# A second attention's weights in two loads, its preparation and Gram moved, and longer zero rows

**Profile.** One profiled execution on the slowest core, in us unless ns is written; L12 is line 12 of the kernel. 1 busy time (PEld: TensorE's weight loads), 2 busy tenths in 40 slices (PEclk: granted clock), 3 DMA queues, 4 the chain that ended last, 5 costly groups with the idle time before them and its releaser, 6 DMA issues.

```text
span 123.2 us, 3556 instructions; the slowest of 8 cores (119.0 to 123.2 us)
## 1 busy us (share of the span) xinstructions
PE 109.8 (89%) x1505; PEld 83.4 (68%) x1505; DVE 62.2 (50%) x255; ACT 47.0 (38%) x125; POOL 5.9 (5%) x17
## 2 busy tenths in 40 slices
PE   7994899989999998899999999968759999999960
PEld 7883896768777775568989989442346656677830
DVE  2605613403367224831258999999941306753232
ACT  4197212412532123556332001560010325799910
POOL 4000000000310000000000000040000301000000
PEclk9999755555999999999555555556995558999999
DMA  4889999999999940299999999700000000000000
GB/s 102 201 193 295 347 342 344 305 338 320 359 353 317 333 178 0 53 335 317 308 311 317 320 374 424 320 6 5 0 5 0 0 0 5 0 5 0 5 0 16
DMA packets 3815, 22.96 MB, mean 186 GB/s; under 512 B 468, under 2 KB 1074, under 8 KB 1624
## 3 DMA queue, kind: packets, MB, share of 16 engines
q1 hardware_dynamic: 3656, 22.65, 55.8%
q10 hardware_dynamic: 144, 0.09, 0.2%
HBM read 22.68 MB, written 0.05 MB: 185 GB/s over the span
## 4 chain that ended last, share of the span: by engine, by line
PE 63%; DVE 20%; DMA 6%; issue 3%; ACT 3%; SPq 2%; DVEq 0%
PE psum L551 14%; PE psum L527 10%; DMA side<-side_pack 6%; PE psum L533 6%; PE psum L359 6%; DVE second_l L1230 5%; DVE second_l L1237 4%; PE psum L437 3%; DVE second_l L1256 3%; PE psum L444 2%; PE psum L613 2%; DVE second_l L1266 2%; PE psum L632 2%; PE psum L467 1%; PE psum L650 1%
## 5 line engine op out<-in xcount | busy, mean ns | idle before, releaser
L551 PE MATMUL psum<-second_l,hid 128*64 128x192 f32 x192 | 17.3, 330 | 0.5 <-issue 0.5
L794 ACT ACT_TABLE_LOAD x13 | 16.7, 1283 | 1.4 <-PEq L1471 1.2
L359 PE MATMUL psum<-idle 128*64 128x128 bf16 x158 | 15.3, 258 | 1.7 <-ACT std L799 1.7
L1090 DVE STREAM_TRANSPOSE turned<-psum 128x384 f32<-128x384 f32 x16 | 8.6, 567 | 15.1 <-PE psum L533 13.9
L551 PEld LDWEIGHTS psum<-second_l,hid 128*64 128x64 f32 x192 | 13.4, 137 | 3.7 <-issue 2.1
L359 PEld LDWEIGHTS psum<-idle 128*64 128x64 bf16 x158 | 12.7, 135 | 3.6 <-ACT std L799 2.1
L860 ACT ACTIVATE hid<-turned,first_b 128x64 f32<-128x64 f32 x48 | 11.9, 336 | 4.6 <-issue 3.7
L527 PE MATMUL psum<-first_l,xm 128*32 128x192 f32 x256 | 13.3, 354 | 0.1
L527 PEld LDWEIGHTS psum<-first_l,xm 128*32 128x32 f32 x256 | 8.1, 117 | 3.5 <-issue 1.1
L1230 DVE TENSOR_TENSOR second_l<-second_l 128x128 f32<-128x128 f32 (+13 forms) x30 | 8.3, 280 | 0.2
L857 ACT ACTIVATE hid<-turned 128x384 f32<-128x384 f32 x8 | 4.0, 525 | 10.5 <-DVE turned L1090 10.5
(11 more groups left out here) (230 smaller groups left out, 153.9 us busy)
## 6 DMA issues: line engine op xcount, KB each, us to landing
first_l<-w_l SPq DMA_DIRECT2D x8, 1152.0 KB, 17.7
second_l<-w_l SPq DMA_DIRECT2D x8, 1152.0 KB, 19.9
att<-att_pack SPq DMA_DIRECT2D x1, 1478.0 KB, 31.6
second_l<-tok_w SPq DMA_DIRECT2D x2, 288.0 KB, 4.4
second_l<-att_pack SPq DMA_DIRECT2D x1, 439.5 KB
late<-late_consts SPq DMA_DIRECT2D x1, 368.0 KB, 13.5
second_l<-x_pack SPq DMA_DIRECT2D x1, 198.0 KB, 2.8
row<-rows SPq DMA_DIRECT2D x1, 192.0 KB, 7.1
```

The costliest lines, as they stand in the source:

```text
L359: mm(bk[0:64, 384:512], idle[:, 0:64], idle[:], start=True, stop=True)
L551: last = mm(bank[6 + p % 2][64 * a:64 * a + TOK, 0:D], hid[:, (2 * p + a) % HELD, f, :], w[:, a, f, :], start=f == 0, stop=f == FCH - 1)
L794: f(unused[:, loaded[0]:loaded[0] + 1], idle[:, 0:1], func)
L1090: v.transpose(turned[:, e % 2].rearrange("p f (u t) -> p u f t", u=2), bank[e % UP_BANKS][:, 0:2 * UPW].rearrange("p (u f j) -> p u f j", ...
```

**Timings so far.**

| | us |
|---|---|
| time, median of 3 runs | 125.78 (123.81 to 126.11) |
| the profiled execution's own time | 125.07 |
| its span on the slowest core (core 3) | 123.2 |
| spans of cores 0 to 7 | 119.0, 120.9, 120.7, 123.2, 122.2, 121.7, 121.2, 120.2 |
| mean granted TensorE clock, cores 0 to 7 | 0.842, 0.783, 0.843, 0.778, 0.745, 0.745, 0.774, 0.766 |
| core 3, TensorE behind the token products: 18 zero rows, then idle | 1.17, 1.73 |
| busy on core 3: TensorE, VectorE, ScalarE | 109.8, 62.2, 47.0 |
| core 3, share of the chain of waits that ended last: TensorE, VectorE, DMA | 63%, 20%, 6% |
| `att1` in one load of 1478 KB, issue to landing | 31.6 |
| `late` constants, 368 KB, issue to landing | 13.5 |

**Task.**

```python
h = tok(x)                                     # patches -> (32, 16, 192)
h = layernorm(h + attention0(h))               # gated position bias, 12 heads of 16
h = layernorm(h + ffn0(h))                     # 8 experts, top 2, SiLU
h = layernorm(h + attention1(h))
h = layernorm(h + ffn1(h))                     # 8 experts, top 2, exact GELU

# attention1
left, right = shift(x)                         # neighbours in an image
dxprev = 0.5 * (left + right) - x
m = tanh((x + dxprev * time_maa_x) @ maa_w1).reshape(B, T, 5, 32)
mw, mk, mv, mr, mg = einsum('btcd,cde->cbte', m, maa_w2)
xw, xk, xv, xr, xg = (x + dxprev * (time_maa_i + mi) for each i)
r, k, v, g = xr @ Wr, xk @ Wk, xv @ Wv, silu(xg @ Wg)
w = time_decay + tanh(xw @ decay_w1) @ decay_w2
# A: decayed scores from r, k and cumulated -exp(w), masked lower and upper
kn = k / norm(k)
P = eye(T) + exp(clip(softplus(lucid_temp) * (kn @ kn.T), -20, 20))
y = A @ solve(P, v)                            # per image and head, T = 16
return groupnorm(y) * g @ Wo
```

**Modification.** The load of the late constants is cut to the two that the experts need (`iota8`, `join`), and the masks follow behind the first part of `att1`; the constants behind `upper` are no longer loaded. `att1` comes in two loads: the columns up to `maa_w2` on 96 rows, and the rest on 128. Of VectorE's preparation, the scaling of `maa_w1` stays ahead of the join but behind the last addition, and the folding of the values' mean goes behind the copy of the difference in the second attention. There, the Gram products go ahead of the second half of the mix that makes the four remaining offsets. The counts of zero rows change: 18 to 32, 8 to 9 and 6 to 8 around the first attention's start, 8 to 7 ahead of the second, 2 to 3 and 1 to 2 a step in the last steps of the solve, 10 to 13 and 2 to 3 behind it.

```diff
--- before.py
+++ after.py
@@ -46,7 +46,7 @@
 UP_BANKS, HELD = 4, 8
 GROUPS = HH // 2
 SCORE_BANKS, GRAM_FIRST, DECAY_FIRST, APART = slice(0, 3), 2, 5, 256
-WARM = dict(start=44, tok=16, y=18, norm=8, h0t=6, softmax=6, ctx=4, wo=24, x=4, h2=14, h2n=8, xd=8, knx=6, gs=6, ew=8, qk=5, y1=10, y1t=2, h3=10, h3n=5)
+WARM = dict(start=44, tok=16, y=32, norm=9, h0t=8, softmax=6, ctx=4, wo=24, x=4, h2=14, h2n=7, xd=8, knx=6, gs=6, ew=8, qk=5, y1=13, y1t=3, h3=10, h3n=5)
 
 
 def _columns(*spec):
@@ -61,17 +61,18 @@
     ("ident", 128), ("head6", HH), ("quad", 4), ("off_pair", 32), ("one", 1), ("euler", 1), ("rms_eps", 1), ("ln_eps", 1),
     ("fold_eps", 1), ("gn_eps", 1))
 LATE, NLATE = _columns(
-    ("shift", TOK), ("cums", 2 * TOK), ("image", 128), ("lower", 32), ("upper", 32),
-    ("iota8", 8), ("eye16", T), ("join", TOK),
-    ("own_channel", RH), ("to_even", 128), ("to_odd", 128))
+    ("iota8", 8), ("join", TOK), ("shift", TOK), ("cums", 2 * TOK), ("lower", 32), ("upper", 32),
+    ("image", 128), ("eye16", T), ("own_channel", RH), ("to_even", 128), ("to_odd", 128))
+ROUTED, MASKED_TO = LATE["shift"][0], LATE["image"][0]
 ROW, NROW = _columns(("b_proj", D), ("g_out", D), ("ln_gamma", D), ("ln_beta", D))
 SIDE, NSIDE = _columns(("posb", HH * T), ("gru", HH), ("bg", 8), ("gate_b", NEXP), ("ln_w", HC), ("ln_b", HC),
                        ("router", 2 * NEXP), ("gate", 2 * NEXP))
 XP, NXP = _columns(("x", PCH * TOK), ("gin", PCH), ("lucid", HH))
 ATT0, NATT0 = _columns(("wt", 2 * 3 * D), ("wg", 8), ("lora_a", 2 * 3 * RANK), ("wo", 2 * D))
 NEAR = ATT0["wo"][0]
-ATT1, NATT1 = _columns(("maa_w1", 2 * 160), ("maa_w2", 2 * D), ("maa", 12), ("w4", 2 * 4 * D), ("dw1", 2 * 64),
+ATT1, NATT1 = _columns(("maa_w1", 2 * 160), ("maa", 12), ("w4", 2 * 4 * D), ("maa_w2", 2 * D), ("dw1", 2 * 64),
                        ("dw2", D), ("wo", 2 * D))
+CHANNELS = ATT1["maa_w2"][0]
 
 
 def vit_tower(nc, early_consts, late_consts, rows, side_pack, x_pack, tok_w, att0_pack, att1_pack,
@@ -250,14 +251,14 @@
         unused = sb("unused", [128, 16])
         idle = sb("idle", [128, 128], BF16)
 
-        names = """ld_early ld_late ld_row ld_side ld_x ld_tok0 ld_tok1 ld_att0 ld_wo ld_att1 ld_b st_out
+        names = """ld_early ld_late ld_masks ld_mixes ld_row ld_side ld_x ld_tok0 ld_tok1 ld_att0 ld_wo ld_att1 ld_b st_out
             xg_ready xsum_ready tok_ss tok_y y_ready h0_ready gate_w_ready ones_set idle_set zeros_set
             a0_tr h0t_ready a0_low low_ready a0_gate a0_first k1_ready q1_ready v1_ready
             a0_k a0_q a0_v qk_ready gate_in gate_exp
             a0_s s_shift s_exp p_ready a0_pt pt_ready a0_ctx ct_ready a0_wo
             h1_ready x_ready ff_tr xm_ready xr_ready ff_lg lg_read top_in top_exp acc_init
             up_mm turned_ready h_ready gates_ready gates_t b1_tr first_b_ready dn_mm acc_add join_mm
-            h2_ready a1_tr own_ready diff_ready folded maa_tr maa_turned a1_mt mt_ready a1_mm xdx_ready
+            h2_ready a1_tr own_ready diff_ready maa_scaled folded maa_tr maa_turned a1_mt mt_ready a1_mm xdx_ready
             a1_k ksq_ready a1_n2 root_ready kn_ready scale_ready a1_gram gs_ready sys_in sys_exp
             a1_v v_ready parity_ready sys_ready others_set pivot_ready norm_ready
             a1_t1 t1_ready a1_w ew_ready a1_cs cs_ready ex_ready a1_r r_ready a1_g g_ready dk_ready
@@ -335,10 +336,12 @@
                 first_weights(0, p)
                 second_weights(0, p)
                 if p == 0:
-                    sp.dma_start(late[:], late_consts).then_inc(S["ld_late"], 16)
+                    sp.dma_start(late[:, 0:ROUTED], late_consts[:, 0:ROUTED]).then_inc(S["ld_late"], 16)
                     sp.dma_start(second_b[:], b2).then_inc(S["ld_b"], 16)
                     sp.dma_start(b1_rows[:], b1.rearrange("a p (f c) -> (a p f) c", f=FCH)).then_inc(S["ld_b"], 16)
-            sp.dma_start(att1[:], att1_pack).then_inc(S["ld_att1"], 16)
+            sp.dma_start(att1[0:HC, 0:CHANNELS], att1_pack[0:HC, 0:CHANNELS]).then_inc(S["ld_att1"], 16)
+            sp.dma_start(late[:, ROUTED:MASKED_TO], late_consts[:, ROUTED:MASKED_TO]).then_inc(S["ld_masks"], 16)
+            sp.dma_start(att1[:, CHANNELS:NATT1], att1_pack[:, CHANNELS:NATT1]).then_inc(S["ld_mixes"], 16)
 
             sp.wait_ge(S["dn_mm"], EP - 1)
             for p in range(EP):
@@ -597,7 +600,7 @@
                     keep_warm(WARM["h2n"], bank[4])
 
             def attention1():
-                pe.wait_ge(S["folded"], 1)
+                pe.wait_ge(S["ld_masks"], 16)
                 pe.wait_ge(S["h2_ready"], 1)
                 to_channels(h2, bank[0]).then_inc(S["a1_tr"], 1)
 
@@ -661,8 +664,10 @@
                 pe.wait_ge(S["own_ready"], 1)
                 low_mix(bank[7], 128, 160, 0)
                 pe.wait_ge(S["diff_ready"], 1)
+                pe.wait_ge(S["maa_scaled"], 1)
                 low_mix(bank[7], 128, 160, 1).then_inc(S["a1_mt"], 1)
                 own_keys(0)
+                pe.wait_ge(S["ld_mixes"], 16)
                 pe.wait_ge(S["mt_ready"], 1)
                 mixed(bank[2], MIX_ALONE)
                 own_keys(1)
@@ -673,7 +678,6 @@
                 for hh in range(2):
                     last = mm(bank[1][64 * hh:64 * hh + TOK, 0:HH], ksq[:, hh, :], c("head6", HC), start=True, stop=True)
                 last.then_inc(S["a1_n2"], 1)
-                low_mix(bank[6], 0, 128, 1).then_inc(S["a1_mt"], 1)
 
                 pe.wait_ge(S["kn_ready"], 1)
                 for g in range(GROUPS):
@@ -686,7 +690,9 @@
                                           knx[rows, a, hh, t], start=True, stop=True)
                 last.then_inc(S["a1_gram"], 1)
 
+                low_mix(bank[6], 0, 128, 1).then_inc(S["a1_mt"], 1)
                 offsets(bank[7], 2)
+                pe.wait_ge(S["folded"], 1)
                 halves(bank[0], own, 2, True, False)
                 pe.wait_ge(S["mt_ready"], 2)
                 mixed(bank[7], 2)
@@ -746,7 +752,7 @@
                 nc.tensor.transpose(bank[0][0:HC, 0:128], gb, c("ident")).then_inc(S["a1_gbt"], 1)
                 for k in range(9, 12):
                     pe.wait_ge(S["pivot_ready"], k)
-                    stay_warm(2, bank[2])
+                    stay_warm(3, bank[2])
                 pe.wait_ge(S["amt_ready"], 2)
                 mm(bank[5][0:TOK, 0:D], c("ident", TOK)[:, 0:TOK], h2[:], start=True, stop=False)
                 pe.wait_ge(S["gbt_ready"], 1)
@@ -755,7 +761,7 @@
 
                 for k in range(12, T):
                     pe.wait_ge(S["pivot_ready"], k)
-                    stay_warm(1, bank[2])
+                    stay_warm(2 if k < T - 1 else 1, bank[2])
                 pe.wait_ge(S["xt_ready"], 1)
                 solution = xt1.rearrange("p c (b i h) -> p b c i h", b=2, i=2)
                 for h in range(HH):
@@ -1113,9 +1119,9 @@
                     if p >= 2:
                         add(p - 2)
                 add(EP - 2)
+                add(EP - 1)
                 if l == 0:
-                    prepare_attention1()
-                add(EP - 1)
+                    scale_mixes()
                 dve.wait_ge(S["join_mm"], l + 1)
                 joined = bank[6][0:TOK, 0:D]
                 if l == 0:
@@ -1123,13 +1129,18 @@
                 else:
                     layer_norm(joined, final[:], "out_ready")
 
-            def prepare_attention1():
-
-                v.memset(t1[64:65, :], 1.0).then_inc(S["ones_set"], 1)
-                v.tensor_tensor(scaled_image[:], bc(temp[:, 3], 1, 2), bc(c("lower")[:, 0:32:T], 2, HH), ALU.mult)
+            def scale_mixes():
+
                 dve.wait_ge(S["ld_att1"], 16)
                 for ch in range(2):
-                    v.tensor_scalar(maa_w1x[:, ch], maa_w1[:, ch], maa[:, ch, 0:1], None, ALU.mult)
+                    ins = v.tensor_scalar(maa_w1x[:, ch], maa_w1[:, ch], maa[:, ch, 0:1], None, ALU.mult)
+                ins.then_inc(S["maa_scaled"], 1)
+
+            def fold_values():
+
+                v.memset(t1[64:65, :], 1.0).then_inc(S["ones_set"], 1)
+                dve.wait_ge(S["ld_masks"], 16)
+                v.tensor_tensor(scaled_image[:], bc(temp[:, 3], 1, 2), bc(c("lower")[:, 0:32:T], 2, HH), ALU.mult)
                 wv = w4[:, :, 2].rearrange("p c (h k) -> p c h k", k=HD)
                 mean = v_mean[:].rearrange("p (c h) -> p c h", c=2)
                 link(v.tensor_reduce(mean, wv, AX.X, ALU.add))
@@ -1139,6 +1150,7 @@
                 dve.wait_ge(S["a1_tr"], 2)
                 v.tensor_copy(xd[:, 1].rearrange("p c k -> p (c k)"), bank[1][0:HC, 0:2 * TOK]).then_inc(S["diff_ready"], 1)
                 diff = xd[:, 1].rearrange("p c k -> p (c k)")
+                fold_values()
                 dve.wait_ge(S["diff_ready"], 1)
```

**Forecast.** The slowest core, 3 at 123.2 us, was taken to bound the kernel, then core 4 at 122.2. Clock -1.0, earlier weights -0.5, rows +0.5 and later clock -0.5 gave -1.5 from 125.78: 124.3 us, range 121.9 to 126.6.

**Outcome.** New time over old: 0.9463, so faster.

| | before | after |
|---|---|---|
| time, median of 4 runs | 124.87 us (123.81 to 126.11) | 120.44 us (117.19 to 125.08) |
| the profiled execution's own time | 125.07 us | 117.19 us |
| its span, slowest core | 123.2 us (core 3) | 115.2 us (core 2) |
| spans of all cores | 119.0 to 123.2 us | 112.6 to 115.2 us |
| mean granted clock, cores 0 to 7 | 0.745 to 0.843 | 0.859 to 0.894 |

The ratio is 0.9463, with a 95% interval of 0.9422 to 0.9504; it sets the two faster executions of the changed kernel (117.19 and 117.27 us) against the two faster of the kernel before (123.81 and 123.96), and in the two that it leaves out of the changed kernel some cores ran at a lower clock, which is why the plain median is higher.

A forecast was written before the change was run, and what follows sets the result against it.

The forecast's parts named there:

- what the early fall was worth: First attention: longer zero rows keep the clock on cores 1 and 3, the kernel ends with core 4, about 1 us less.
- the floor: Whole kernel: once cores 1 and 3 fall in with the others, the next slowest, core 4 at 122.2 us, sets the end.
- The clock behind the solve: Behind the second attention's solve: added zero rows bring the clock back later in the kernel, counted as -0.5 us.
- The charge for the rows in the solve: End of the solve: six added rows cost up to 1.3 + 1.0 us at half clock, taken as +0.5 on average.
- The moves: End of layer 0: earlier weights and moved preparation return about 1.8 us on core 0, only waiter; -0.5 us in the sum.
- Gram ahead of the mix: Second attention: the system's entries come 1 us earlier, the values no sooner, so about 0.1 us.

**Why the prediction was right in its direction and far too small.**

The kernel became faster by a ratio of 0.9463 (0.9422 to 0.9504), which is some 6.7 us. I had forecast 124.3 us, 1.5 under 125.78, and the undisturbed runs took 117.19 and 117.27 us, below the range.

Some terms first. The early rows of zeros are those around the first attention's start (18 to 32, 8 to 9, 6 to 8), and the late rows those in the last steps of the solve and behind it. The join is the product that adds up the experts' halves at the end of a layer. The turned solution is the result of the second attention's solve, transposed by VectorE. An early fall is a granted clock at half for 17 us or more in the first attention. A fall behind the solve is a clock at half there for longer than a dip of 3 to 4 us. A capped core is one whose clock stays at 0.81 outside the stretches at half clock.

**The main cause.** The longer rows of zeros keep TensorE at 2.4 GHz in two stretches where it had fallen to 1.2. Both show in the slowest core of each profile, 123.2 us before and 115.2 after: the start up to the first experts shrank from 31.48 to 26.64 us, and the second experts up to the join from 21.87 to 19.51 us. These 7.2 us are nearly the whole 8.0. Over the 72 cores of nine profiled executions (the kernel before, the changed kernel twice, and six kernels with a part of the change), sorted by the counts of zero rows that the kernel had in the stretch in question:

| | old counts | new counts |
|---|---|---|
| early fall (half clock in the first attention) | 10 of 32 cores | 1 of 40 |
| idle between 9 and 15 us, mean of a core | 1.18 us | 0.48 us |
| fall behind the solve | 19 of 24 | 3 of 40 |
| turned solution to second join, uncapped cores, mean | 27.8 us | 26.1 us |
| the same, capped cores | 31.5 us | 29.4 us |

The last three rows leave out the eight cores of the kernel that had new counts only behind the solve and not inside it; there one fell. Beside a kernel before that took 125.63 us, the zero rows alone took 123.15 us, the change without the early rows 124.95, without the late rows 124.99, and the moves with no added rows 127.37. The profiled executions of all four had capped cores, so these times don't give the sizes of the parts.

An early fall costs a core 5 to 6 us: the 11 fallen ones reach the first join at 51.4 to 55.8 us, and the others at 45.3 to 49.2. All 11 had idled between 0.79 and 2.49 us there; none of the 38 cores that idled less fell, and 23 that idled as long did not. The idle time goes with the odds of a fall and does not settle the fall itself. The Trainium skill, "TensorE: Matmul & The Clock Gate", Part 1, "What's actually happening", says that the throttled clock is the default and that activity releases it. In these two stretches the traces agree: with the waits filled by rows of zeros the clock stayed up, and the slowest core has 26 more matmuls and 5.4 us less busy time. In the second attention they do not: on core 2 of the changed kernel TensorE was busy, by the profile, for 15.77 of the 16 us from 56 to 72 us, and the granted clock was 0.50.

**The step that failed: what the early fall was worth.** The profile before had an early fall on cores 1 and 3. I took these two for the only thing that avoiding it would change, set the next slowest core (core 4, 122.2 us) as the floor, and so gave it 1.0 us. The runs showed 4.84 us on the slowest core, and 5 to 6 us between fallen cores and the others. Nor is the fall a trait of cores 1 and 3: in other executions it struck cores 0, 1, 2, 3, 5 and 6. At 10 cores in 32, an execution of eight cores has at least one with a chance of 1 - (22/32)^8 = 0.95, an estimate that takes the cores as independent; all four profiled executions with the old counts had one. It was a term of the whole kernel.

**The floor itself was wrong.** I held the other cores' spans fixed, though most of them lose the fall behind the solve. Core 0 took 28.7 us from the turned solution to the second join before, and 25.4 after. Core 4, the floor, went from 122.2 to 113.9 us. Part of that is no doing of the change: it was capped in the profile before and not in the one after, and a capped core takes 22.98 us for the second experts up to the join, where an uncapped one takes 19.51. Core 4 before, 104 to 116 us, at 0.81:

```profile
104.00:116.00 12.00, 12.00 (x178) 8.96 (x164) 3.58 (x8) 9.18 (x34) 0.00 (x0) 0.81 0.01 3
```

**The clock behind the solve was mis-sized.** I gave it 0.5 us, and charged as much for the rows in the solve. Measured, it is 1.7 us on the mean of uncapped cores and 2.1 on capped ones, and each fall avoided is 2 to 3 us. With new counts only behind the solve (13 rows instead of 10, and 3 instead of 2), and none added inside it, seven of eight cores kept the clock, so the rows behind it are enough in the one execution that was profiled. The rows inside the solve alone were not run.

**The charge for the rows in the solve did not come.** I feared up to 2.3 us. The product waited behind the turned solution for at most 1.16 us, and 0.26 on the mean over 40 cores with the new counts, the same as over 24 with the old. I had multiplied the count by the duration at half clock, though six rows fall into waits for the elimination steps. That they bring any gain isn't shown either: without them, four uncapped cores took 26.0 us from the turned solution to the second join, and 30 with them 26.1; four capped cores, of which one fell, took 30.4, and ten with them 29.4.

**The moves: right mechanism, wrong reach.** The moves are the two loads of the second attention's weights, the preparation behind the last addition, and Gram ahead of the mix. I wrote that only core 0 waited for these weights. In the trace before, four cores did, for 0.47 to 2.91 us. With the moves TensorE idles 0.61 us ahead of the first join on all 48 cores; without them 0.61 to 3.50 us on 24. On uncapped cores that had not fallen early, the experts up to the first join take 21.0 us with the moves (25 cores) and 22.3 without (10), and the stretch from there to the transpose of the values 15.2 and 16.0 us. That is 2.1 us for a core that arrives early, against the 1.8 I named. The second part of it comes with the clock: the six cores that idled 2.35 us or more ahead of the join fell to half clock between 47 and 50 us, and no other core did. The gain counts only once no core falls early, as fallen cores arrive later than the weights.

**Gram ahead of the mix: about nothing, but not by the sizes forecast.** I had the entries of the system 1 us earlier and the values no sooner. The entries are complete 2.37 us ahead of the transpose of the values instead of 2.12, so 0.25 us earlier, and VectorE then waits for the values. On capped cores the values come 15.1 us behind the first join with the moves and 14.9 without. No run moved Gram alone. Timeline of the changed kernel, core 2:

```profile
61.14 0.38 DVE L1249 TENSOR_TENSOR second_l<-second_l 128x224 f32<-128x224 f32 x1
61.93 0.45 DVE L1292 STREAM_TRANSPOSE second_l<-vs 128x256 f32<-128x256 f32 x1 [0.41 <-ACT vs L899]
```

**What the cap leaves open.** The executions of the changed kernel behind the 0.9463 had no core capped, while the profile before has four. Yet core 3, the slowest there, was not capped (1.00 from 36 to 44 and from 104 to 116 us), so the cap is not what made its 123.2 us. The kernel with only the late rows was once profiled with no core capped, and took 123.10 us, 5.9 above the changed kernel's 117.19. Its slowest core (121.0 us) had fallen behind the solve in spite of the rows, and the next (120.3) had fallen early and is 5.1 us above the changed kernel's slowest. So without a cap the early rows and the moves are worth some 5 us together, as far as one execution of each can tell. With capped cores the change brings less: in a session in which its profiled execution had six cores capped, the changed kernel took 122.21 us at best and the kernel before 123.24. How much it brings on the mean of such executions isn't settled, nor how the 5 us divide between early rows and moves.

**What to carry to other kernels.**

When the time is that of the slowest of several cores, read a clock fall in any one of them as a chance per core and execution, and price it for the slowest: a 5 us fall at 31% a core is nearly always there on some core. Before holding the next slowest core as a floor, ask which of the other changes move it as well, and whether its own clock would be the same in another execution. Rows of zeros that fill a wait cost only what sticks out of it, so price them by what the engine waits for next; and a load that comes earlier gains only on cores that arrive before it.

**What the runs showed of the hardware.**

TensorE's granted clock fell to half on one core and not on another with the same program, and not by the idle time alone: in one execution 1.63 us kept it, and 0.67 with 0.41 us lost it. Once fallen in the first attention, it came back between 31 and 36 us on all 11 cores. After 2.35 us or more of idle time ahead of the first join it fell on six cores of six. The fall in the second attention was there on every core of all nine executions, whatever the counts of rows: the mean granted clock from 56 to 72 us was 0.50 to 0.72. The cap of 0.81 came on pairs of neighbouring cores as well as on four, and not in every execution.
